# A Block that closes without GpSimd's transfer drain, in a state-space and mixture-of-experts layer on one core

## What was changed

The Block is opened with an option by which GpSimd doesn't drain its transfers where the Block closes. Ahead of the wait for all stores, GpSimd's program gets a wait for all fetches, the two unused ones included.

```diff
-        block = ctx.enter_context(nc.Block())
+        block = ctx.enter_context(nc.Block(no_gpsimd_drain=True))
...
             run_expert(0, NE - 2)
             first, end = expert_tiles(NE - 1)
             run_tiles(first, end)
+            pool.wait_ge(s_in, end * 32 + 64)
             pool.wait_ge(s_out, end * 32 + 32)
```

## What the kernel has to compute

```python
x = L0_attn_x
x = x + _L0_attn_ref(_layernorm(x, axis=-1), ...)
x = x + _L0_ffn_ref(_layernorm(x, axis=-1), ...)
return x

# _L0_attn_ref
u = x @ W_in + b_in
gate = jax.nn.sigmoid(x @ W_gate + b_gate)
h = h @ A + u_t @ Bm            # one step of the scan over time
y = (jnp.einsum('btn,dn->btd', hs, C) + jnp.einsum('btn,dn->btd', u, D)) * gate
return y @ W_out + b_out

# _L0_ffn_ref
logits = jnp.einsum('btd,ed->bte', x, router_w)
expert_ids = jnp.argmax(jax.nn.softmax(logits, axis=-1), axis=-1)
mask = jax.nn.one_hot(expert_ids, E, dtype=x.dtype)
h = jnp.square(jax.nn.relu(jnp.einsum('btd,edh->ebth', x, expert_fc)))
output = jnp.einsum('ebtd,bte->btd', jnp.einsum('ebth,edh->ebtd', h, expert_proj), mask)
```

## The kernel as it stood

| | before |
|---|---|
| device time, median of 3 | 434.11 us (433.39 to 435.22) |
| device time of the profiled execution | 434.78 us |
| span of the profiled execution | 433.1 us |
| TensorE matmul busy | 393.9 us (91%) |
| VectorE busy | 262.6 us (61%) |
| ScalarE busy | 217.4 us (50%) |
| GpSimd busy | 230.9 us (53%) |
| a fetch, from issue to landing, median | 2.9 us |

### One profiled run, no edit

The page is one execution under the profiler, slowest core; times in us unless marked ns, Lnnn a source line. Parts: engine busy times, 40 slices in busy tenths (PEclk is TensorE's granted clock), DMA queues, the critical chain, the costliest instruction groups (busy, mean ns, idle before and its releaser), DMA issues.

```text
span 433.1 us, 8976 instructions
## 1 busy us (share of the span) xinstructions
PE 393.9 (91%) x2939; PEld 361.4 (83%) x2940; DVE 262.6 (61%) x530; ACT 217.4 (50%) x425; POOL 230.9 (53%) x241
## 2 busy tenths in 40 slices
PE   4699999999998768999999999999999999999980
PEld 2388888857777658999999998999999899999970
DVE  2777574436778791665765667665666766575660
ACT  3165854415343251857545658446645754654440
POOL 3283486323435052587753777845763773775331
PEclk9999999989999886999999999999999999999995
DMA  7930000000221710322341242421441141102110
GB/s 223 357 148 2 2 0 2 2 0 2 101 93 66 267 74 25 117 96 103 124 159 37 114 134 50 191 89 46 122 146 44 66 184 49 31 25 62 33 43 19
DMA packets 13729, 37.31 MB, mean 86 GB/s; under 512 B 2572, under 2 KB 8079, under 8 KB 11664
## 3 DMA queue, kind: packets, MB, share of 16 engines
q1 hardware_dynamic: 9648, 26.90, 17.4%
q0 software_dynamic: 4064, 10.20, 8.1%
HBM read 28.53 MB, written 9.60 MB: 88 GB/s over the span
## 4 chain that ended last, share of the span: by engine, by line
PE 76%; DVE 9%; ACT 6%; issue 4%; DMA 1%; POOL 1%; DVEq 1%; SPq 0%; POOLq 0%; ACTq 0%
PE bank L716 20%; PE bank L717 19%; PE bank L718 19%; PE bank L721 8%; ACT wh L661 3%; PE bank L924 2%; DVE gate L1217 2%; ACT gate L669 2%; PE bank L793 2%; PE bank L760 2%; DMA rows<-x_in_dram 1%; PE bank L915 1%; DVE bank L1230 1%; PE bank L839 1%; PE bank L791 1%
## 5 line engine op out<-in xcount | busy, mean ns | idle before, releaser
L716 PE MATMUL bank<-xe_h,wl 128*128 128x256 f32 x320 | 91.2, 285 | 2.3 <-DVE xe_l L1223 1.4
L716 PE MATMUL bank<-wh,hid_l 128*128 128x256 f32 x320 | 92.1, 288 | 0.0
L717 PE MATMUL bank<-xe_l,wh 128*128 128x256 f32 x320 | 90.5, 283 | 0.0
L718 PE MATMUL bank<-xe_h,wh 128*128 128x256 f32 x320 | 90.5, 283 | 0.0
L718 PE MATMUL bank<-wh,hid_h 128*128 128x256 f32 x320 | 90.5, 283 | 0.0
L717 PE MATMUL bank<-wl,hid_h 128*128 128x256 f32 x320 | 90.5, 283 | 0.0
L669 ACT ACTIVATE gate<-bank 128x512 f32<-128x512 f32 x80 | 47.6, 595 | 78.0 <-PE bank L718 78.0
L1230 DVE SCALAR_TENSOR_TENSOR bank<-bank,gate 128x512 f32<-128x512 f32 x80 | 55.9, 699 | 43.5 <-ACT gate L669 43.2
L389 POOL TENSOR_TENSOR wl<-wraw,wh 128x1024 fp32r<-128x1024 f32 x28 | 67.0, 2422 | 1.1 <-ACT wh L661 0.8
L716 PEld LDWEIGHTS bank<-xe_h,wl 128*128 128x128 f32 x320 | 61.3, 192 | 3.3 <-DVE xe_l L1223 1.6
L718 PEld LDWEIGHTS bank<-xe_h,wh 128*128 128x128 f32 x320 | 61.3, 192 | 0.0
(11 more groups left out here) (188 smaller groups left out, 727.1 us busy)
## 6 DMA issues: line engine op xcount, KB each, us to landing
wraw<-fc_dram SPq DMA_DIRECT2D x8, 1024.0 KB, 4.8
wraw<-proj_dram SPq DMA_DIRECT2D x8, 1024.0 KB, 4.9
x_rows<-rows SPq DMA_DIRECT2D x4, 1064.0 KB, 4.1
rows<-x_in_dram SPq DMA_DIRECT2D x8, 512.0 KB, 7.4
fetched<-x_rows,id_in POOLq DMA_INDIRECT x42, 2.9
out_dram<-gate,id_out POOLq DMA_INDIRECT x40
place_s<-place_dram SPq DMA_DIRECT2D x1, 264.0 KB, 6.4
w_gate_s<-w_gate_dram SPq DMA_DIRECT2D x1, 256.0 KB, 6.2
```

Of the source, the lines that this page charges most:

```text
L716: pe.matmul(dst, lhs[1], rhs[0], start=start, stop=False)
L717: pe.matmul(dst, lhs[0], rhs[1], start=False, stop=False)
L718: return pe.matmul(dst, lhs[0], rhs[0], start=False, stop=stop)
```

## Measured

The kernel now needs 1.5% less time.

The changed kernel takes 427.65 us at the median of 7 runs (426.63 to 430.78), the kernel before 434.11 us (433.39 to 435.57, 7 runs beside it). The ratio is 0.9845, with a 95% interval from 0.9817 to 0.9873. By the ratio that is 6.7 us less (434.11 x 0.0155), between 5.5 and 7.9 us.

A forecast was written before the change was run, and what follows sets the result against it. In the tail TensorE no longer bounds anything; GpSimd's last store, then its DRAIN, set the end. The sum was 434.11 - 7.02 (DRAIN) + 0.04 (new wait) + 0.17 (cheap remainder) = 427.3 us, range 426.0 to 429.8 us.

The forecast's parts named there:

- The DRAIN lies wholly on the path that sets the end: Tail after the last expert tile: GpSimd's DRAIN, 425.8 to 432.8 us, sets the end; removing it saves all 7.02 us.
- the predicted saving of 6.8 us: Whole kernel, tail only: minus 7.02 us DRAIN, plus 0.04 us wait and 0.17 us remainder, from 434.11 to 427.3 us.
- The new wait costs nothing: GpSimd's added wait for fetches: already met, last fetch landing near 423 us; no waiting, only 0.04 us with register arithmetic.
- Something cheap may stay in place, 0.17 us: Block's close: a short GpSimd DRAIN may replace the long one, 0.17 us like that at the program's start.
- The rival, housekeeping that the end of the program must do anyway: Program's end: an ordinary DRAIN or the execution's end takes over the 7 us, time stays 434.1 us; one chance in ten.
- Nothing ahead of 424 us changes: Everything before the tail: the first 424 us stay as they are, within the 1.8 us by which three runs spread.

## Afterwards

### Why the prediction was right

**The main cause.** At the close of the Block GpSimd executed a DRAIN, an instruction that ends only after all that GpSimd has to do ahead of it. It took 7.02 us (7,023 ns) with nothing else running, and the option removes it. With the option alone, without the new wait, the ratio was 0.9851; with the new wait alone it was 0.9998; the change as a whole had 0.9845. In the changed kernel with three DRAINs put in by hand, the one behind the last store, with 84 transfers issued since the one before it, took 6.94 us, the two others about 0.2 and 0.07 us, and the time was again that of the kernel before (ratio 1.0013, 0.9985 to 1.0042).

**The DRAIN lies wholly on the path that sets the end: right.** The prediction took all 7.02 us off the time. The last store had landed when the DRAIN began (GpSimd's wait for it was over at 425.7 us), the barrier followed at its end, and the core's other engines had nothing left to do. In the traces the stretch from the end of the last store's issue to the end of the span shrank from 8.6 to 1.5 us, 7.1 us. The median of the runs fell by 6.5 us, by the ratio 6.7 us (5.5 to 7.9), so the predicted saving of 6.8 us lies within what was measured.

**The new wait costs nothing: right.** The prediction had the last fetch land near 423 us, ahead of the last store, and gave the wait 0.04 us of arithmetic. With the wait alone the kernel took 434.35 us against 434.05 us (ratio 0.9998, 0.9976 to 1.002), and its DRAIN was the same 7,023 ns. The 0.04 us are too small for these runs to show; in the trace the arithmetic of the waits (43 ns at 425.8 us and 32 ns at 427.0 us) ran before the last store's issue had ended at 427.60 us.

**Something cheap may stay in place, 0.17 us: not so, and without weight.** The prediction allowed for a short DRAIN of GpSimd. After the change there is none at all, and 0.2 us lie between GpSimd's last branch and the barrier.

**The rival, housekeeping that the end of the program must do anyway: it didn't come.** The prediction gave it one chance in ten that an ordinary DRAIN or the end of the execution would take the 7 us over. Nothing did. The device time of the profiled execution exceeds its span by 1.7 us before (434.78 to 433.1) and after (430.78 to 429.1). GpSimd's DRAIN at the start of the program takes 0.174 us in both. A cost for each transfer exists, though. In one execution with four DRAINs put in by hand, a DRAIN took 0.05 us and 0.082 us for each transfer that GpSimd had issued since its last DRAIN, whether it moves one row or 128: 5.72 us after 69, 1.37 us after 16, 0.70 us after 8. GpSimd issues 85 in the kernel before, and by this line they come to 7.02 us, as measured. What becomes of that work where the DRAIN is left out no run here shows. Nor is the DRAIN a wait for transfers in flight: with 4.7 us of other work put before it, it still took 7.0 us after that work, and the time rose by 4.7 us.

**Nothing ahead of 424 us changes: right of the program, not of the one execution profiled.** The profiled execution of the changed kernel issued its last store 3.1 us later than that of the kernel before; with the option alone it was 0.6 us later. The first of these is the slowest of the seven runs of the changed kernel (430.78 us against a median of 427.65 us), and 2.9 of the 3.1 us come from TensorE's speed before 30 us. That is not of the change: the kernel before with only the new wait added shows the same; see the last section. Compared by spans alone, the two profiles would give the change 4.0 us instead of 6.5.

### What to carry to other kernels

A DRAIN of GpSimd cost in proportion to the number of transfers that GpSimd had issued since its last one (0.082 us each here), even when all had been waited for. So a kernel with many of them pays some microseconds at the close of its Block, where, as here, nothing is left to hide it. In this kernel GpSimd's program waits for the semaphores of all its transfers itself, and with the closing DRAIN left out the time fell from 434.11 to 427.65 us; the wait added for the fetches, met by then, cost nothing that could be measured (ratio 0.9998). Look for such a cost behind the last busy instruction: the span of the kernel before ended 8.6 us after it, and neither the busy times nor the chain of waits names what filled them; the line that closes the Block does.

### What the runs showed of the hardware

**A DRAIN of GpSimd can start early in the trace.** Its shown duration then holds what GpSimd has yet to finish. With 4.63 us of subtractions put between the last wait and the closing DRAIN, the DRAIN is shown with 11.7 us, 7.0 of them after the subtractions. A DRAIN put in behind the first transfer is shown with 2.33 us, about 0.2 of them after GpSimd's work ahead of it. Count from the end of the work ahead to the DRAIN's end.

**TensorE changed speed 7 us apart in two executions of the same work.** In the profile before, matmuls of 128x256 follow each other every 0.21 us up to 23.3 us and every 0.12 us from then on. In the profile after, they do so only from 30.1 us on. Both steps on the timeline (start, duration), first in the profile before, at 23.27 us, then in the one after, at 30.13 us:

```profile
23.06 0.41 PE L718 MATMUL bank<-xt_h,w_gate_h 128*128 128x256 f32 x1
23.27 0.38 PE L716 MATMUL bank<-xt_h,w_gate_l 128*128 128x256 f32 x1
23.49 0.29 PE L717 MATMUL bank<-xt_l,w_gate_h 128*128 128x256 f32 x1
23.61 0.28 PE L718 MATMUL bank<-xt_h,w_gate_h 128*128 128x256 f32 x1
```

```profile
29.70 0.41 PE L717 MATMUL bank<-xt_h,w_gate_l 128*128 128x256 f32 x1
29.91 0.41 PE L718 MATMUL bank<-xt_l,w_gate_h 128*128 128x256 f32 x1
30.13 0.34 PE L719 MATMUL bank<-xt_h,w_gate_h 128*128 128x256 f32 x1
30.31 0.28 PE L717 MATMUL bank<-xt_h,w_gate_l 128*128 128x256 f32 x1
30.43 0.28 PE L718 MATMUL bank<-xt_l,w_gate_h 128*128 128x256 f32 x1
```

256 columns in 0.21 us come to 1.2 GHz, the lower of the two levels (1.2 and 2.4 GHz). Against the profile before, ScalarE's instructions run 0.2 us late at 23 us and 2.9 us late by 30 us, and stay there until about 90 us; that is nearly the whole 3.1 us by which this execution lies above its median. TensorE was busy without a break in both, from 22 to 30 us, and the granted clock of this stretch is shown as 1.00 in both. That column doesn't show the step: the trace's record of the granted clock has its first entry, the full level, only at 23.5 us and at 30.2 us, and the column reads 1.00 ahead of it. The late step isn't of the change. In the kernel before with the new wait alone, which keeps the DRAIN, the profiled execution has the first entry at 30.5 us, and took 437.99 us against its median of 434.35 us. With the option alone it is at 24.4 us, and that execution took 428.32 us against 428.12 us. What sets the moment no run here shows. The Trainium skill, in "TensorE: Matmul & The Clock Gate", section "What's actually happening", has TensorE at its lower level by default and says that the moment of the rise varies by ±500 ns. The traces agree that it varies, but by 6.8 us (23.3 us and 30.1 us in one and the same stage), and here the measurement decides.
